# Softmax attention: split operands and one-pass products against plain fp32 products in the row halves of TensorE

**Profiler page.** How to read it: one execution, slowest core, us unless ns; L and a number is a source line. 1 busy time by engine, 2 the same in 40 slices (tenths; PEclk the granted TensorE clock), 3 DMA queues, 4 the chain that set the end, 5 groups by cost and what they waited for, 6 DMA issues and landing times. The chain is left out here.

```text
span 1821.3 us, 38274 instructions
## 1 busy us (share of the span) xinstructions
PE 1627.3 (89%) x12578; PEld 1259.8 (69%) x12578; DVE 1178.6 (65%) x2306; ACT 896.2 (49%) x1939; POOL 654.5 (36%) x389
## 2 busy tenths in 40 slices
PE   4799999999999999999999999995587988558799
PEld 2577777777777777777777777774455766445577
DVE  5466766576666766676667666675485685548467
ACT  2566666666666666666666666662131202213110
POOL 1633453344433443345334443442227002032700
PEclk7899999999999999999999999998588998858799
DMA  2000000000000000000000000001702000070201
GB/s 76 9 33 16 16 16 32 16 16 16 32 16 16 16 19 29 16 16 16 32 16 16 16 32 16 16 16 25 171 20 53 1 2 8 7 186 23 53 1 47
DMA packets 62794, 53.44 MB, mean 29 GB/s; under 512 B 12320, under 2 KB 57376, under 8 KB 62240
## 3 DMA queue, kind: packets, MB, share of 16 engines
q1 hardware_dynamic: 60448, 48.18, 9.3%
q0 software_dynamic: 2304, 4.72, 1.1%
HBM read 27.72 MB, written 8.39 MB: 20 GB/s over the span
## 5 line engine op out<-in xcount | busy, mean ns | idle before, releaser
L663 DVE TENSOR_REDUCE negmax<-S 128x1 f32<-128x640 f32 (+7 forms) x512 | 385.9, 754 | 260.0 <-PE S L422 254.9
L576 ACT ACTIVATE probs<-S,negmax 128x640 f32<-128x640 f32 (+7 forms) x512 | 379.4, 741 | 347.1 <-DVE negmax L663 331.7
L439 PEld LDWEIGHTS TP<-ident,probs 128*128 128x128 f32 x2320 | 256.6, 141 | 157.5 <-issue 143.2
L715 POOL TENSOR_TENSOR KL<-KT,KH 64x1024 fp32r<-64x1024 f32 x132 | 323.9, 2454 | 107.7 <-ACT KH L535 92.5
L439 PE MATMUL TP<-ident,probs 128*128 128x128 f32 x2320 | 355.1, 280 | 8.1 <-ACT PT L552 7.6
L419 PE MATMUL S<-KH,Q 128*128 128x512 f32 (+3 forms) x768 | 301.9, 393 | 11.3 <-POOL KL L715 11.3
L452 PE MATMUL O<-PT,V 128*64 128x128 f32 x4668 | 311.6, 278 | 0.0
L640 DVE COPY PT<-TP 128x512 f32<-128x512 f32 (+3 forms) x386 | 203.1, 554 | 151.8 <-PE TP L439 148.2
L708 POOL TENSOR_TENSOR Q<-QT,Q 64x1024 fp32r<-64x1024 f32 x66 | 156.3, 2369 | 359.7 <-ACT Q L535 337.6
L452 PEld LDWEIGHTS O<-PT,V 128*64 128x64 f32 x4668 | 249.5, 136 | 20.5 <-issue 5.6
L419 PE MATMUL S<-KL,Q 128*128 128x512 f32 (+3 forms) x768 | 256.2, 346 | 0.0
(11 more groups left out here) (174 smaller groups left out, 2113.3 us busy)
## 6 DMA issues: line engine op xcount, KB each, us to landing
xb<-XT SPq DMA_DIRECT2D x32, 512.0 KB, 3.3
w_f<-w_in SPq DMA_DIRECT2D x16, 512.0 KB, 8.0
wqk<-wqk_in SPq DMA_DIRECT2D x32, 128.0 KB, 2.1
table<-xn_f SPq DMA_DIRECT2D x8, 512.0 KB, 3.7
wu<-wu_in SPq DMA_DIRECT2D x33, 64.0 KB, 2.8
X<-x_in SPq DMA_DIRECT2D x4, 512.0 KB, 5.9
keyrow_f<-keyrow_in SPq DMA_DIRECT2D x4, 512.0 KB, 6.1
keylow_f<-keyrow_in SPq DMA_DIRECT2D x4, 512.0 KB, 9.7
```

The lines of the kernel that those rows point to most:

```text
L439: last = nc.tensor.transpose(TP[n % 2][:, (k - a) * P:(k - a + 1) * P], probs[:, h, pi % 2, k * P:(k + 1) * P], ident[:, :])
L576: nc.scalar.activation(probs[:, h, i % 2, 0:w], S[h][:, 0:w], ACT.Exp, bias=negmax[:, i % 2, h:h + 1], accum_out=rowsum[:, u, i, h:h + 1]) ...
L663: nc.vector.tensor_reduce(out=negmax[:, i % 2, h:h + 1], in_=S[h][:, 0:(i + 1) * P], op=ALU.max, axis=AX.X, negate=True).then_inc(max_read ...
L715: nc.gpsimd.tensor_tensor(KL[rows, par, h, :], KT[OWN[h], :], KH[OWN[h], par, h, :].bitcast(F32), ALU.subtract).then_inc(k_split, 1)
```

**Old kernel.**

| | before |
|---|---|
| time, median of 3 runs (lowest to highest) | 1824.22 us (1823.96 to 1825.11) |
| the profiled execution: its time, its span | 1823.07 us, 1821.3 us |
| TensorE busy (share of the span) | 1627.3 us (89%) |
| VectorE busy | 1178.6 us (65%) |
| ScalarE busy | 896.2 us (49%) |
| GpSimd busy | 654.5 us (36%) |
| L419, score products, high part, x768 | 301.9 us |
| L419, score products, low part, x768 | 256.2 us |
| TensorE idle before its first score product (at 54.59 us), ended by GpSimd's L715 | 10.13 us |

**Task.**

```python
x = L0_attn_a_x
x = x + attn_a(layernorm(x), w_q, w_k, w_v, w_u, b_u)
...
def attn_a(x, w_q, w_k, w_v, w_u, b_u):
    q, k, v = ((x @ w).reshape(bs, n, 16, 64) for w in (w_q, w_k, w_v))
    scale = 1.0 / sqrt(64)
    dot = einsum('bqhd,bkhd->bhqk', q * scale, k * scale)
    dot = where(tril(ones((n, n))), dot, -inf)
    att = softmax(dot, axis=-1)
    out = einsum('bhqk,bkhd->bqhd', att, v).reshape(bs, n, 1024)
    return out @ w_u + b_u
```

**Modification.** Q2, KH and KL, the roundings and subtractions that fill them, and their semaphores are gone. QT and KT get a second buffer, and the scores are fp32 products over 64 rows, taken from QT and KT at the partitions of each head: for each block first head 0, then head 1. Both heads of a tile are issued in one call at the tile's head, after a wait for both exponentials of the tile before; the second call, between the first head's turn and the value products, is gone.

```diff
-        QT = sb("QT", [P, N])
-        KT = sb("KT", [P, N])
-        Q2 = sb("Q2", [P, 2, 2, N], F32R)
-        KH = sb("KH", [P, 2, 2, N], F32R)
-        KL = sb("KL", [P, 2, 2, N], F32R)
+        QT = sb("QT", [P, 2, N])
+        KT = sb("KT", [P, 2, N])
...
-        OWN, OTHER = (HI, LO), (LO, HI)
-
-        def round_part(eng_copy, n, par, h):
-
-            if n == 0:
-                return eng_copy(Q2[OWN[h], par, h, :], QT[OWN[h], :])
-            return eng_copy(KH[(OWN if n == 1 else OTHER)[h], par, h, :], KT[OWN[h], :])
+        OWN = (HI, LO)
...
-            def scores(j, u, i, h):
+            def scores(j, u, i):
                 s = 2 * BT * j + BT * u + i
                 if i == 0:
-                    pe.wait_ge(part_dve if h else part_act, (2 * j + u + 1) * 3)
-                    pe.wait_ge(q_split, (2 * j + u) * 2 + h + 1)
-                    pe.wait_ge(k_split, (2 * j + u) * 4 + 2 * h + 2)
-                if i == GT and h == 0:
+                    pe.wait_ge(g_act, A_FIRST + (2 * j + u) * A_PAIR)
+                    pe.wait_ge(g_dve, D_FIRST + (2 * j + u) * D_PAIR)
+                if i == GT:
                     pe.wait_ge(ot_scaled, 2 * (2 * j + u) + 2)
-                pe.wait_ge(exp_ready, EXP0 + 2 * s - 1 + h)
+                pe.wait_ge(exp_ready, EXP0 + 2 * s)
                 for a, b in blocks_of(i):
-                    for part in (KH, KL):
-                        nc.tensor.matmul(S[h][:, a * P:b * P], Q2[:, u, h, i * P:(i + 1) * P],
-                                         part[:, u, h, a * P:b * P], start=part is KH,
-                                         stop=part is KL and b != i + 1)
-                nc.tensor.matmul(S[h][:, i * P:(i + 1) * P], ident_bf[:, :], causal[:, :],
-                                 start=False, stop=True).then_inc(scores_ready, 1)
+                    for h in range(2):
+                        nc.tensor.matmul(S[h][:, a * P:b * P], QT[OWN[h], u, i * P:(i + 1) * P],
+                                         KT[OWN[h], u, a * P:b * P], start=True, stop=b != i + 1)
+                for h in range(2):
+                    nc.tensor.matmul(S[h][:, i * P:(i + 1) * P], ident_bf[:, :], causal[:, :],
+                                     start=False, stop=True).then_inc(scores_ready, 1)
...
             with pe.Fori(0, NP // 2) as j:
                 for u in range(2):
                     for i in range(BT):
-                        scores(j, u, i, 0)
+                        scores(j, u, i)
                         kind, half, _ = FILLS[i]
                         if i == 0:
                             pe.wait_ge(pair_loaded[1 - u], 32 * (j + 1) if u == 0 else 32 * (j + 2))
@@ -479,10 +457,8 @@
                         pair_fill(kind, half, 1 - u, n)
                         if i == 2:
                             turn_rinv(2 * j + u, 0)
+                            turn_rinv(2 * j + u, 1)
                         turn(j, u, i, 0)
-                        scores(j, u, i, 1)
-                        if i == 2:
-                            turn_rinv(2 * j + u, 1)
                         sum_values(j, u, i)
                         turn(j, u, i, 1)
...
-                nc.scalar.activation(dst[:, half * GC:(half + 1) * GC], G[:, :], ACT.Copy,
+                nc.scalar.activation(dst[:, par, half * GC:(half + 1) * GC], G[:, :], ACT.Copy,
                                      scale=SCALE_QK if kind == "q" else 1.0).then_inc(g_act, 1)
...
-            def part(n, par, a_done, d_done):
-                act.wait_ge(g_act, a_done)
-                if n:
-                    act.wait_ge(g_dve, d_done)
-                round_part(lambda dst, src: nc.scalar.activation(dst, src, ACT.Copy), n, par, 0)\
-                    .then_inc(part_act, 1)
-
-            for n in range(3):
-                part(n, 0, copied(FIRST, "q" if n == 0 else "k", "act"), copied(FIRST, "k", "dve"))
...
-                                if kind == "q":
-                                    act.wait_ge(q_split, (2 * j + u + 1) * 2)
-                                if kind == "k":
-                                    act.wait_ge(k_split, (2 * j + u + 1) * 4)
-                                    act.wait_ge(part_dve, (2 * j + u + 1) * 3)
                                 empty_act(kind, half, 1 - u)
                         copy_runs(j, u, i)
-                        if i in PART_ACT:
-                            n = PART_ACT.index(i)
-                            part(n, 1 - u, A_FIRST + (2 * j + u) * A_PAIR + copied(FILLS, "q" if n == 0 else "k", "act"),
-                                 D_FIRST + (2 * j + u) * D_PAIR + copied(FILLS, "k", "dve"))
             J = NP // 2
...
-                    nc.vector.tensor_copy(KT[:, half * GC:(half + 1) * GC], G[:, :]).then_inc(g_dve, 1)
+                    nc.vector.tensor_copy(KT[:, par, half * GC:(half + 1) * GC], G[:, :]).then_inc(g_dve, 1)
...
-            def split(par, p):
-
-
-                for h in range(2):
-                    pool.wait_ge(part_act if h == 0 else part_dve, 3 * p + 1)
-                    pool.nop(nofuse=True)
-                    nc.gpsimd.tensor_tensor(Q2[OTHER[h], par, h, :], QT[OWN[h], :], Q2[OWN[h], par, h, :].bitcast(F32),
-                                            ALU.subtract).then_inc(q_split, 1)
-                    pool.wait_ge(q_split, 2 * p + h + 1)
-                for h in range(2):
-                    pool.wait_ge(part_act if h == 0 else part_dve, 3 * p + 2)
-                    for n, rows in enumerate((OWN[h], OTHER[h])):
-                        pool.nop(nofuse=True)
-                        nc.gpsimd.tensor_tensor(KL[rows, par, h, :], KT[OWN[h], :], KH[OWN[h], par, h, :].bitcast(F32),
-                                                ALU.subtract).then_inc(k_split, 1)
-                        pool.wait_ge(k_split, 4 * p + 2 * h + n + 1)
...
-            split(0, 0)
             with pool.Fori(0, NP // 2) as j:
                 for u in range(2):
                     widen(2 * j + u)
-                    split(1 - u, 2 * j + u + 1)
```

More of the change, by code:

```diff
@@ L278, in attention_a @@
         g_dve = sem("g_dve")
[L279 to L282, removed]
         y_added = sem("y_added")
@@ L618, in _ @@
                     empty_dve(kind, half, 0, 0, 0)
[L619 to L626, removed]
             dve.wait_ge(bu_loaded, 16)
@@ L668, in _ @@
                                 dve.wait_ge(proj_ready, len(FIRST) + (2 * j + u) * BT + i + 1)
-                                if kind == "k":
-                                    dve.wait_ge(k_split, (2 * j + u + 1) * 4)
-                                    dve.wait_ge(part_act, (2 * j + u + 1) * 3)
                                 if kind == "y":
@@ L679, in _ @@
                             scale_output(2 * j + u, 1)
[L680 to L683, removed]
             J = NP // 2
```

**Effect.** The kernel now needs 18.1% more time.

The changed kernel takes 2153.78 us (median of 4 runs, 2148.71 to 2161.82) where the kernel before takes 1824.09 us: 1.181 times as long, with a 95% interval of 1.177 to 1.186, or 330 us more.

What follows compares the result with a forecast made beforehand. The prediction took TensorE to bound the attention stage. It added 300 us of waits to 1824 us and took off 12 us at the start: about 2115 us, range 2020 to 2215.

Steps and rivals of the forecast that it cites:

- the one that the prediction named: Attention stage: the stagger is lost, so both heads' scores wait for both exponentials of the tile before; about 300 us.
- The waits: TensorE ahead of scores: tiles 2 to 7 wait 1.1 to 2.1 us each, 9 to 10 us a pair, about 300 us.
- The chain: Behind tile 5's scores: first maximum, copies, y added, second maximum and exponential, about 5.1 us.
- the wait was put at 2 us: Tile 5: TensorE has only 3.0 us of fill, transposes and value products, so it waits 2 us.
- The row halves overlap: Score products: the two row halves overlap except in a tile's first pass; if not, some 150 us more.
- The score work stays about the same: Score products over eight tiles: 10 to 11 us a pair, hardly less than 12.5.
- The start: Before the first score product: TensorE's 10 us wait is won, about 12 us in all.
- The prediction's 291 us: Whole kernel: the predicted rise from 1824 to about 2115 us, 300 us of waits less 12 at the start.
- The prediction's way to the other side: Attention stage: maxima and exponentials run earlier, waits mostly hidden, about 1790 us; chance of faster by over 0.2%: 0.05.

**Why the prediction was right, and which of its terms was not.**

The main cause is the one that the prediction named. Before, the scores of a pair's second head were computed behind the first head's transposes, so that the maximum and exponential of one head ran under products of the other. The change computes both heads' scores at once, after both exponentials of the tile before, and TensorE then waits in six of eight tiles, 8.2 us a pair. Three numbers show it. Issuing both heads' scores together behind both exponentials, with the old products kept, took the kernel to 2180.5 us, 353 us more than before. Leaving the changed kernel's products and TensorE's order alone and only letting VectorE take both maxima before its copies took it from 2153.8 to 1870.7 us. And in the changed kernel TensorE stood idle for 35 of 200 us in the attention stage, each time for the exponential, against 1 us before.

Point by point:

- *The waits, put at 9 to 10 us a pair and about 300 us in all.* Right in kind and nearly in size: 8.2 us a pair, 262 us. The chain was put at 5.1 us behind tile 5's scores and took 4.9 (from 691.74 us, where the fill begins, to 696.66, the end of the exponential); the wait was put at 2 us and was 1.7. It falls where the durations of the rows before said it would, since no operation of the chain changed its length.
- *The row halves overlap.* Right: both heads' scores of the last tile take 1.99 us, one head's alone 1.98, and 3.70 us with both heads in the same half (the whole kernel then 2504.1 us).
- *The score work stays about the same (10 to 11 us against 12.5), not put into the sum.* From the first score product to the start of what follows the mask product, the eight tiles take 11.7 us a pair before and 10.3 after, at the full clock. But from the start of eight transposes to the first score product there are 0.85 us before and 1.02 after, as the last section shows, eight times a pair; and the value products, which now follow the transposes directly, start 0.12 us later behind them than the score products did. Together TensorE's own work grew by about 1 us a pair, some 30 us in all. In the same order of work, fp32 products took 1870.7 us and the split ones 1889.3, and 14 of those 18.6 us are the later first score product of the split ones.
- *The start, put at 12 us.* The first score product comes 10.9 us earlier.
- *The missing term: TensorE's clock.* In 28 of 32 pairs the granted clock fell to half, the level of 1.2 GHz, for 3.4 us, behind the wait ahead of tile 3. That tile then takes 6.37 us to the next tile's scores where a pair with the full clock takes 4.73: 1.64 us, about 46 us over 28 pairs. Taking both maxima first in tile 2 alone removed that wait (1.7 us a pair, 54 us) and all but one of the falls in the pairs, and gave 101 us. The prediction counted no clock at all.

The sum of what was measured: 32 * (46.1 - 36.9), as a pair without a fall of the clock takes 46.1 us and one of the kernel before 36.9: 294 us, of which 262 are waits and about 30 TensorE's own work; 46 for the clock; 11 back at the start: 329 us, against 330 measured. The prediction's 291 us lacked the clock and the 30 us of TensorE's own work, 76 us together, and had the waits some 40 us too long. Half of what it missed was thus made up by luck, and it came out 39 us low, inside its range.

The prediction's way to the other side, waits that turn out mostly hidden, at 1790 us, needed VectorE to take the maxima earlier than its order of instructions allows. With both maxima taken first in every tile, the kernel took 1870.7 us, still more than before: even with nearly all waits hidden there was nothing to win, since TensorE's own work had not shrunk.

A pair of that kernel takes 38.7 us, 1.8 more than before: about 0.9 us more waiting (TensorE is idle for 5.8 of 200 us there, for 1.0 before) and about 1 us more work of TensorE. Over 32 pairs that is 58 us, less 11 at the start.

What stays open is what draws the clock down, and why four of 32 pairs are spared. With the split products kept and both heads issued together, TensorE waited as long ahead of tile 3 (1.64 us) with the clock at full, and the fall came in tile 5 of every pair. So which wait the fall follows differs from kernel to kernel; whether taking away another wait of the changed kernel would have ended the falls as well, no run tests.

**What to carry to other kernels.**

Where two streams take turns on a saturated engine, the turn-taking is what hides each stream's round trip through the other engines. Before merging them to make the products cheaper, add up the whole round trip of the later stream (here the first maximum, the copies that stand between, the second maximum and the exponential) and hold it against the work that is left to cover it. If they must be merged, look at the order of the engine in the middle first: moving VectorE's two maxima together gave back 283 of 330 us without touching a product. And a product over half the rows is cheap only beside its twin from the other half: with the two heads' products apart and the stagger back, TensorE never waited and the kernel still took 2152.4 us, each group taking 0.37 us beyond its streaming.

**What the hardware showed that was not expected.**

**Going over to half-array products costs time.** Eight transposes and then a score product, in the timeline of the kernel before (128-row product) and of the one after (64-row product):

```profile
689.29 1.09 PE L439 MATMUL TP<-ident,probs 128*128 128x128 f32 x8
690.14 0.36 PE L419 MATMUL S<-KH,Q 128*128 128x256 f32 x1
```
```profile
714.91 1.09 PE L417 MATMUL TP<-ident,probs 128*128 128x128 f32 x8
715.94 0.70 PE L397 MATMUL S<-KT,QT 64*128 64x256 f32 x4
```

The start comes 0.85 us after that of the transposes in the one and 1.03 in the other, though nothing was waited for. At the other end, four 64-row passes of 512 columns, 1.71 us of streaming, hold the next 128-row product off for 1.91 us. About 0.1 us of that stands behind the first pass, as 0.08 does in the 128-row products of the kernel before; the other 0.1, behind the last pass, does not stand there. The Trainium skill says in "TensorEngine Tiling (Array Packing)", section Tiling Modes, that changing the tiling mode drains the engine. The trace agrees, with 0.17 us on the way in and about 0.1 us on the way out.

**Short waits can bring the clock down.** The longest wait of TensorE in the pairs of the changed kernel is 1.73 us, and its busy share is 82%. Still the granted clock goes to 1.2 GHz for 3.4 us in 28 of 32 pairs, there behind the wait of 1.63 us that follows tile 2. With that wait alone removed, one fall was left in the 32 pairs, in tile 5 behind a wait of 1.7 us, and 101 us were won. With the split products and both heads issued together, the same wait was there and the fall came in all 32 pairs in tile 5, behind a wait of 1.85 us. In these two kernels with a fall in nearly every pair the falls come 47.8 us apart, which is also the length of a pair. What draws the clock down at one of these waits and not at another no run here tells.

**A rounding that lasts until GpSimd is done.** With the split operands and the maxima first, one of VectorE's two roundings of K to fp32r (64x1024) in each pair took 2.2 us and the other 0.69 us; in the kernel before, both took 0.69 us. The long ones began while a subtraction of GpSimd was running, and ended 0.55 us after it. Here the two subtractions of the first row end at 671.96 us and the rounding at 672.50:

```profile
667.07 4.89 POOL L715 TENSOR_TENSOR KL<-KT,KH 64x1024 fp32r<-64x1024 f32 x2 [3.67 <-ACT KH L536]
...
670.32 2.18 DVE L301 CAST KH<-KT 64x1024 fp32r<-64x1024 f32 x1
```

The same distance of 0.55 us stands behind all 32 such roundings of K, and behind the long roundings of the kernel before (Q, 1.89 us) and of the one with the split products and both heads issued together (K, 2.02 us). Of the short ones most had no subtraction beside them; in the kernel before, one a pair began 0.04 us before a subtraction's end, and the next subtraction began beside it, without making it longer. So the traces fit a rounding that is held until the subtraction under way has ended; no run took the subtraction away to prove it.
